# A two-layer decoder: Layer 1's context attention with weights multiplied in advance

**Profile.** The page is one execution under the profiler, slowest core; times in us unless marked ns, Lnnn a source line. Parts: engine busy times, 40 slices in busy tenths (PEclk is TensorE's granted clock), DMA queues, the critical chain, the costliest instruction groups (busy, mean ns, idle before and its releaser), DMA issues.

```text
span 1955.6 us, 45202 instructions
## 1 busy us (share of the span) xinstructions
PE 1670.2 (85%) x19209; PEld 1098.6 (56%) x19224; DVE 1118.8 (57%) x2310; ACT 896.6 (46%) x1641; POOL 230.8 (12%) x392
## 2 busy tenths in 40 slices
PE   4788888888635848999999999999999999999986
PEld 1454444554335734665675665665665665675663
DVE  6477777767542344376376367367367268268253
ACT  1454445544301214455455465365365465455442
POOL 0110011100143320011011011011011011011010
PEclk8999788888668879999999999999999999999997
DMA  7400000000074150000000000000010010000000
GB/s 273 167 22 23 28 14 27 22 23 16 8 155 60 36 176 4 20 17 12 19 18 12 18 19 12 5 32 12 3 34 12 3 35 12 3 3 4 4 2 6
DMA packets 51303, 66.95 MB, mean 34 GB/s; under 512 B 6599, under 2 KB 41905, under 8 KB 50243
## 3 DMA queue, kind: packets, MB, share of 16 engines
q1 hardware_dynamic: 47971, 60.23, 9.5%
q0 software_dynamic: 2560, 3.46, 1.9%
q10 hardware_dynamic: 576, 0.39, 0.1%
HBM read 41.73 MB, written 24.12 MB: 34 GB/s over the span
## 4 chain that ended last, share of the span: by engine, by line
PE 59%; DVE 21%; ACT 7%; issue 5%; another core or an unknown queue 3%; POOL 2%; DMA 1%; SPq 0%; DVEq 0%; ACTq 0%; PEldq 0%; POOLq 0%
PE psum L998 6%; PE psum L789 5%; PE psum L617 5%; PE psum L891 5%; DVE peak L1279 4%; PE psum L632 3%; PE psum L646 3%; ACT prob L1155 3%; PE psum L878 3%; DVE w_shared L1279 2%; PE psum L784 2%; PE psum L849 2%; PE psum L924 2%; DVE kx L1405 2%
## 5 line engine op out<-in xcount | busy, mean ns | idle before, releaser
L1155 ACT ACTIVATE prob<-psum 128x1024 f32<-128x1024 f32 (+1 forms) x352 | 322.5, 945 | 230.3 <-PE psum L832 77.7
L1279 DVE TENSOR_REDUCE w_shared<-psum 128x4 bf16<-128x1024 f32 x128 | 153.8, 1225 | 130.8 <-PE psum L686 69.6
L1279 DVE TENSOR_REDUCE peak<-psum 128x4 bf16<-128x1024 f32 (+1 forms) x160 | 190.0, 1218 | 29.2 <-PE psum L733 15.8
L1308 DVE TENSOR_TENSOR qt<-qt,psum 128x1024 f32<-128x1024 f32 x64 | 77.1, 1215 | 135.6 <-PE psum L978 135.6
L1452 POOL TENSOR_TENSOR rstd<-moments,eps 128x2 f32<-128x2 f32 x64 | 15.3, 239 | 1010.6 <-DVE moments L1196 1010.6
L617 PE MATMUL psum<-xt,w_late 128*128 128x256 f32 x512 | 130.6, 390 | 1.4 <-PEq L1051 0.6
L789 PE MATMUL psum<-qt,kt 64*128 64x256 f32 x1024 | 131.4, 376 | 0.0
L998 PE MATMUL psum<-w_late,qt 128*128 128x128 f32 x1024 | 127.1, 280 | 0.1
L998 PEld LDWEIGHTS psum<-w_late,qt 128*128 128x128 f32 x1024 | 121.4, 194 | 6.9 <-issue 5.9
L891 PE MATMUL psum<-prob,v_big 128*64 128x256 f32 x1024 | 124.2, 385 | 0.2 <-issue 0.2
L617 PEld LDWEIGHTS psum<-xt,w_late 128*128 128x128 f32 x512 | 90.7, 191 | 25.5 <-issue 9.8
(11 more groups left out here) (289 smaller groups left out, 3151.5 us busy)
## 6 DMA issues: line engine op xcount, KB each, us to landing
zd<-kx SPq DMA_DIRECT2D x24, 512.0 KB, 6.1
union<-zd SPq DMA_DIRECT2D x16, 768.0 KB, 4.4
xg<-union SPq DMA_DIRECT2D x16, 192.0 KB, 2.0
w_late<-in_w1T SPq DMA_DIRECT2D x1, 2816.0 KB, 13.1
kt<-in_w2T SPq DMA_DIRECT2D x4, 704.0 KB
union<-in_x SPq DMA_DIRECT2D x16, 128.0 KB, 2.2
union<-in_xT SPq DMA_DIRECT2D x16, 128.0 KB, 2.3
xtd<-x_out SPq DMA_DIRECT2D x16, 128.0 KB, 2.0
```

Source lines behind the costliest of these rows:

```text
L1155: nc.scalar.activation(prob_of[a][s][:, slot + 2 * i:slot + 2 * i + 2, 0:n], v.pair(step, i)[:, :, 0:n], ACT.Exp, scale=a.scale).then_inc( ...
L1279: nc.vector.tensor_reduce(dst, src, axis=AX.X, op=ALU.max).then_inc(v.free(step), 1)
L1308: tt(unit, unit, flat(v.pair(step)), ALU.mult).then_inc(v.free(step), 1)
```

**Old kernel.**

- time, median of 3 runs (lowest to highest): 1960.37 us (1958.85 to 1965.81)
- the profiled execution: its time, its span: 1957.42 us, 1955.6 us
- busy: PE, PEld, DVE, ACT, POOL: 1670.2, 1098.6, 1118.8, 896.6, 230.8 us
- share of PE, DVE, ACT in the span: 85%, 57%, 46%
- HBM read, written: 41.73 MB, 24.12 MB
- chain that ended last: PE, DVE, ACT: 59%, 21%, 7%

**Task.**

```python
def _L1_xattn_ref(x, context, Wq, Wk, Wv, Wo, bo):
    h, d = (16, 64)
    scale = d ** (-0.5)
    q = (x @ Wq).reshape(b, n, h, d).transpose(0, 2, 1, 3)
    k = (context @ Wk).reshape(b, -1, h, d).transpose(0, 2, 1, 3)
    v = (context @ Wv).reshape(b, -1, h, d).transpose(0, 2, 1, 3)
    sim = jnp.einsum('bhid,bhjd->bhij', q, k) * scale
    attn = jax.nn.softmax(sim, axis=-1)
    out = jnp.einsum('bhij,bhjd->bhid', attn, v)
...
x = _layernorm(x + _L1_xattn_ref(x, ctx_768, L1_xattn_Wq, L1_xattn_Wk, L1_xattn_Wv, L1_xattn_Wo, L1_xattn_bo), axis=-1)
```

**Change tried.** The scores of a head are x Wq_h (c Wk_h)^T, which is x (Wq_h Wk_h^T) c^T; its part of the output is P c (Wv_h Wo_h). The products Wk_h Wq_h^T and Wv_h Wo_h are made once, in a block of steps ("tables") after phase one's first partial iteration. A seventh stream of phase one (G: four KA, four VW) multiplies them with the contexts of two sequences at a time and stores the results in DRAM: for each sequence a (128 x 1024, "keys") and v (128 x 1024, "values", with Wo in them). Phase three loads both by sequence, 512 KB each. Its L1X has no Q, K and V; S and T multiply x itself (128 deep) with a; T's result has the keys of two heads on the partitions; P only sums; B scales the probabilities; W multiplies them with v. TURNS1, TURNS3 and AHEAD3 are new. A few semaphores are merged.

```diff
     elif a is L1X:
-        out = st("Q", 0, 1) + st("C", 0) + st("Q", 2, 3) + st("S", 0) + st("C", 1) + st("S", 1)
+        out = st("S", 0, 1)
...
+def fold_steps():
+
+    return [("KA", "X", 0, i) for i in range(4)] + [("VW", "X", s, i) for s in AB for i in range(2)]
...
-                      + tail_steps(L1, s, context_steps(L1X, s))
+                      + tail_steps(L1, s, [("CK", L1X, s, 0)])
...
-AHEAD1, AHEAD3 = (22, 17, 6, 0, 0, 0), (16, 25, 15, 15, 4, 4)
+AHEAD1, AHEAD3 = (22, 17, 6, 0, 0, 0, 0), (16, 23, 15, 15, 4, 4)
...
                 elif a is L1X:
                     for t in range(2):
-                        for c in range(4 * which, 4 * which + 4):
-                            for u in range(2):
-                                r, o = slice(64 * u, 64 * u + 64), 256 * t + (c % 4) * CTX
-                                last = mm(banks[:, u, o:o + CTX], qb[s][r, c, 128 * t:128 * t + 128], kxb[s][r, c, :],
-                                          start=(t == 0 and c % 4 == 0), stop=True, skip_group_check=True)
+                        last = mm(banks[:, t, :], xb[s][:, 128 * t:128 * t + 128], a_xb[s][:, 512 * which:512 * which + 512],
+                                  start=True, stop=True)
...
+                    for c, cols, x in chunks:
+                        both = flat(sel_h[:, 2 * c:2 * c + 2, :])[:, CTX:CTX + 128]
+                        mm(cols, both, shift_big[s], start=(x == 0), stop=False, skip_group_check=True)
+                    for c, cols, x in chunks:
+                        last = mm(cols, a_x[s][:, 128 * c:128 * c + 128], xt_x[s], start=False, stop=True,
+                                  skip_group_check=True)
...
-                    w = {L1: w1_o, L1X: w1x_o}[a]
+                    w = w1_o if a is L1 else vw_x[s]
...
+            elif kind == "KA":
+                if step[3] == 0:
+                    pe.wait_ge(y.fold_ctx_in, v.at(16, 16))
+                pe.wait_ge(*v.may_fill(step))
+                bank = v.bank(step)
+                for n in range(4):
+                    last = mm(bank[:, 128 * n:128 * n + 128], fold_of(4 * step[3] + n), flat(ctx_f[:, :, :]),
+                              start=True, stop=True)
+                last.then_inc(v.full(step), 1)
+            elif kind == "VW":
+                pe.wait_ge(*v.may_fill(step))
+                bank, c = v.bank(step), slice(4 * step[3], 4 * step[3] + 4)
+                for u in AB:
+                    last = mm(bank[64 * u:64 * u + 64, :].rearrange("p (c o) -> p c o", c=4), ctx_f[:, s, :], fold_v[u][:, c, :],
+                              start=True, stop=True)
+                last.then_inc(v.full(step), 1)
...
             elif kind == "CK":
-                dve.wait_ge(*v.drained(("K", a, s, 0)))
                 if a is L1X:
-                    nc.vector.tensor_copy(flat(kxb[s][:, :, :]), flat(kx[s])).then_inc(y.k16[s], 1)
-                else:
+                    dve.wait_ge(y.fold_in[s], v.at(32, 32))
+                    nc.vector.tensor_copy(a_xb[s], a_x[s]).then_inc(y.k16[s], 1)
...
+        def load_fold(sp, seq, s):
+            sp.dma_start(a_x[s], ad[bass.ds(seq * D, D), :]).then_inc(p3.fold_in[s], 16)
+            sp.dma_start(flat(vw_x[s]), vd[bass.ds(seq * D, D), :]).then_inc(p3.fold_in[s], 16)
...
+            elif kind == "W" and a is L1X and step[3] == 1 and more:
+                sp.wait_ge(*v.drained(("W", a, s, 0)))
+                load_fold(sp, seq + 2, s)
...
+        def tables_tensor(pe):
+            pe.wait_ge(w13_in, 16 * len(raws))
+            for b in (4, 5):
+                pe.wait_ge(p1.free[b], ledger["p1"].per[b] + 1)
+            for n, (what, raw, of, i) in enumerate(tables):
+                bank = psum[:, UNIT_BANK[4 + n % 2], :]
+                if n >= 2:
+                    pe.wait_ge(tables_out, n - 1)
...
+            pe.wait_ge(tables_out, len(tables))
...
             body(-1, (1,))
+            if prepare:
+                prepare(eng)
             for it in range(ITERS - 1):
```

More of the change, by code:

```diff
@@ L102, in phase1_streams @@
                         + ([("RL", "R", s, i) for i in range(4)] if s == 1 else []))
-    return [main(s) for s in AB] + [cross(s) for s in AB] + [router(s) for s in AB]
+    return [main(s) for s in AB] + [cross(s) for s in AB] + [router(s) for s in AB] + [fold_steps()]
 def early_steps(s):
@@ L119, in phase3_streams @@
     return [main(s) for s in AB] + [front(s) for s in AB] + [values(s) for s in AB]
[L122 to L126, removed]
-AHEAD1, AHEAD3 = (22, 17, 6, 0, 0, 0), (16, 25, 15, 15, 4, 4)
+TURNS1 = ("A B D A C G B A2 B A C B G D B C B A2 D2 C D2 B A C D G C B D C2 B D G A B C D B E D B A D E D C D A "
+          "G B F B F E G F A2 E B A2 E F A F2 G F B A2 B A F B A B A C B3 C G A C2 F")
+TURNS3 = ("B3 A3 B D2 A D A D A B D F A D A F B A B A B D A C D3 B C F A C B D A F A B3 C D A E A E B E C B3 D "
+          "A2 B2 A2 C B2 D C A C A C B C B2 C B A B A B A B E A B A D A C B2 A2 B A B A2 B2 A2 B A B A B C A B "
+          "A B2 A2 B A3 C B C A B4 A B3 A B A B2 A B A B2 A B A4 B A3")
+AHEAD1, AHEAD3 = (22, 17, 6, 0, 0, 0, 0), (16, 23, 15, 15, 4, 4)
 def interleaved(streams, turns, aheads):
@@ L135, in interleaved @@
     for turn in turns.split():
-        k = "ABCDEF".index(turn[0])
+        k = "ABCDEFG".index(turn[0])
         for _ in range(int(turn[1:] or 1)):
@@ L164, in fills @@
         if a is L1X:
-            return sums + ["O", "M"]
+            return sums
         return ["O"] if step[3] == 0 else []
@@ L290, in decoder_program @@
         w1_qkv = w_late[:, 0:3072]
-        w1x_q = w_late[:, 3072:4096]
-        w1x_k = w_late[0:DC, 4096:5120]
-        w1x_v = w_late[0:DC, 5120:6144]
+        a_x = [w_late[:, 3072:4096], w_late[:, 4096:5120]]
+        vw_x = [w_late[:, n:n + 1024].rearrange("p (c o) -> p c o", c=8) for n in (5120, 7168)]
         w1_o = w_late[:, 6144:7168].rearrange("p (c o) -> p c o", c=8)
-        w1x_o = w_late[:, 7168:8192].rearrange("p (c o) -> p c o", c=8)
         b1_v = w_late[:, 8192:9216]
@@ L322, in decoder_program @@
         x_out = pair("x_out", [128, 2, D])
-        ctx_t = pair("ctx_t", [DC, 2, CTX])
+        ctx_rows = pair("ctx_t", [128, 2, CTX])
+        ctx_t = [t[0:DC, :, :] for t in ctx_rows]
+        ctx_f = sb("ctx_f", [DC, 2, CTX])
         qt = pair("qt", [128, 8, T])
@@ L332, in decoder_program @@
         kx_ab = sb("kx", [128, 2, 512])
-        kx = [kx_ab[:, s, :].rearrange("p (c k) -> p c k", c=8) for s in AB]
+        a_xb = [flat(t[:, 0:4, :]) for t in kb]
+        xb = [t[:, 1, :] for t in qb]
+        xt_x = [t[:, 0, :] for t in qt]
+        shift_big = [flat(t[:, :, :]).bitcast(BF16) for t in ctx_rows]
         kxb = pair("kxb", [128, 8, CTX], BF16)
@@ L405, in decoder_program, with fold_of @@
         greatest = zeros[:, 2 * (CAP + T):2 * (CAP + T) + CAP]
+        raw_k, raw_v = [w_late[0:DC, n:n + 1024] for n in (0, 1024)]
+        raw_q = w_late[:, 2048:3072]
+        raw_o = w_late[:, 3072:4096].rearrange("p (c k) -> p c k", c=8)
+        turned_k, turned_v = [w_late[:, n:n + 768].rearrange("p (c k) -> p c k", c=8) for n in (4096, 4864)]
+        turned_q = w_late[:, 5632:6656].rearrange("p (c k) -> p c k", c=8)
+        fold_k = [flat(t).bitcast(FP32) for t in (qb[0][:, 2:8, :], qb[1][:, 2:8, :], kb[0][:, 4:8, :])]
+        fold_v = [t[0:DC, :, 384:512] for t in prob]
+        stages = [flat(kb[1][:, 4:8, :]).bitcast(FP32), union[0][:, 896:1408], union[1][:, 896:1408], w_late[:, 8448:8960]]
+        def fold_of(h):
+            n = 8 * (h // 8) + 4 * (h % 2) + h // 2 % 4
+            return fold_k[n // 6][0:DC, 128 * (n % 6):128 * (n % 6) + 128]
         psum = ctx.enter_context(nc.psum_tensor("psum", [128, 8, 512], FP32))
@@ L413, in decoder_program @@
         passed = sem("passed")
+        tables_full = sem("tables_full")
+        tables_out = sem("tables_out")
         class Sync:
@@ L435, in __init__ @@
                 if tag == "p1":
+                    self.ctx_in = n("ctx_in")
+                    self.fold_ctx_in = sem(f"{tag}_fold_ctx_in")
+                    self.fold_kept = sem(f"{tag}_fold_kept")
                     self.r_neg = n("r_neg")
@@ L443, in __init__ @@
                 else:
+                    self.fold_in = n("fold_in")
                     self.r_split = n("r_split")
@@ L533, in attn, with q_cast @@
             def attn(self, a, s):
[L534 to L539, removed]
+                first = lambda x: ("XT" if x is L1X else "Q", x, s, 0)
+                return self.count([first(x) for x in LAYERS[self.tag]], first(a))
+            def q_cast(self, a, s):
+                cast = lambda x: ("XT" if x is L1X else "C", x, s, 0)
+                return self.count([cast(x) for x in LAYERS[self.tag]], cast(a))
             def k_cast(self, a):
@@ L792, in tensor_step @@
                 elif a is L1X:
[L793 to L807, removed]
```

(133 more changed lines are left out.)

68 lines of the change are left out of this document (30 added, 38 removed).

**Estimate beforehand.** The prediction took phase three to be bound by TensorE (busy 574 of 600 us) and phase one not (321 of 390). It summed 1960 - 115 + 55 to 1900 us, range 1860 to 1945, with a chance of 0.87 for faster.

**Outcome.** The kernel now needs 3.1% less time.

The changed kernel takes 1899.7 us (median of 10 runs, 1892.9 to 1910.6), against 1960.4 us: the ratio is 0.969, 95% interval 0.966 to 0.972, so it is about 61 us faster. Its profiled execution took 1908.0 us, 8 us above its median.

What follows compares the result with a forecast made beforehand.

Steps and rivals of the forecast that it cites:

- Phase three shortens by about 115 us: Phase three: removing Layer 1's context queries, keys and values, net of new scores, makes it about 115 us shorter.
- 112 us less were forecast: Phase three: 210 us of TensorE's work leaves, scores of 65 and 27 us come in, net about 112 us.
- the removed values: Phase three: Layer 1's context values, 32 matmuls of 512 columns at 0.51 us for 256, priced at 33 us.
- nearly all on the path: Phase three: nearly all of the net 112 us of TensorE's work removed was claimed to lie on the path.
- I put phase one at 55 us longer: Phase one: the added stream and tables were set to lengthen it by 55 us.
- The mechanism named: Phase one: a stream that waits for no other fills much of 69 idle us; fewer pauses may hold a higher clock.
- 69 idle us: Phase one: TensorE busy 321 of 390 us, leaving 69 idle us, much of which the new stream should fill.
- 20 us of waits: Phase one: the tables stand in line once, each step waiting for a copy, some 20 us.
- The value products of phase one: Phase one: 64 added matmuls of 512 columns for the values, priced at 65 us.
- The key products: Phase one: 128 added matmuls of 128 columns for the keys, priced at 33 us.
- The strongest way to the other side: Phase one: idle time is latency the stream can't fill; some 135 us added, 1980 us in all; chance of slower 0.08.
- the loads of 1 MB for each sequence: Phase three: the new loads of 1 MB for each sequence fit, as DMA is busy 5% there.

**Why the time was forecast well and its terms were not.**

The main cause: TensorE's work on the products with the contexts (85 us) and on the tables (10 us) runs in phase one without lengthening it (529.4 us against 530.4), and phase three, with 81 us less of TensorE's busy time, is 56 us shorter (1176.9 us against 1232.7). Neither is had in full without the new orders, the fixed strings in which the steps of the streams take turns. With phase three's steps in the order of before the changed kernel took 1941.0 us, with phase one's steps in the order of before 1924.4 us. The phases follow each other, so both old orders together should cost 41 + 25 us, an estimate of 1966 us, no better than the kernel before (1960.4). That combination was not run.

That the total came out (forecast 1900 us, measured 1899.7) is luck: it was added up from two terms that were wrong by nearly the same amount, 59 and 56 us by the profiles.

- **"Phase three shortens by about 115 us."** It shortened by 56 us in the profiles, from 1232.7 to 1176.9. This step failed, in two places.

  The amount of work was put too high: 112 us less were forecast, and TensorE's busy time fell by 81 us, in the order of before by 75. About 16 us of the gap is the removed values. The forecast priced them at 33 us, one matmul after the other. The two of a pair, which write different halves of the partitions, ran at the same time, so the two rows of 17.2 us are the same 17 us. The rows, and one pair in the timeline of the kernel before:

```profile
L653 PE MATMUL psum<-w_late,ctx_t 96*64 96x512 f32 x32 | 17.2, 618 | 0.0
L652 PE MATMUL psum<-w_late,ctx_t 96*64 96x512 f32 x32 | 17.2, 618 | 0.0
...
799.24 0.64 PE L652 MATMUL psum<-w_late,ctx_t 96*64 96x512 f32 x1
799.25 0.64 PE L653 MATMUL psum<-w_late,ctx_t 96*64 96x512 f32 x1
```

  In the order of before, some of the rest is that groups which stayed took longer, the spread matmuls 45.2 us instead of 37.4, at a granted clock of 0.96 in the phase against 0.98.

  The larger failure is "nearly all on the path", read from TensorE being busy 574 of 600 us. A matmul that stands between a result and the step that waits for it is busy time, but taking it away brings the wait to light. With the old order the phase was 12 us shorter for those 75 us; idle time ahead of the matmuls that spread the reciprocal sums rose from 12.0 to 61.9 us, 49.6 of it for VectorE's reciprocals. Matmuls put back at that place (58 us) cost 31 us there, where only one of the two sequences had the wait to put them in, and 53 us in the new order, which has no such wait left (1.2 us). The new order shortened the phase by the other 44 us, mainly by having the next sequences' key and value projections in that place.

- **What was still lost in phase three.** TensorE's busy time fell by 81 us (1155.2 to 1074.1) and the phase by 56, so its idle time rose by 25 us. One stretch of each iteration, where the last attention of both sequences runs (the one inside Layer 1's feed-forward part), is now thin. Windows of 10 us of the changed kernel, in one iteration:

```profile
1310.00:1320.00 10.00, 7.81 (x88) 4.37 (x88) 7.12 (x14) 6.21 (x12) 1.46 (x2) 1.00 0.13 52
1320.00:1330.00 10.00, 7.74 (x62) 4.70 (x65) 5.76 (x11) 3.52 (x6) 1.60 (x3) 0.67 0.10 29
1330.00:1340.00 10.00, 9.14 (x102) 4.43 (x99) 6.01 (x9) 4.64 (x7) 0.00 (x0) 0.99 0.01 2
```

  TensorE is busy 7.8 of 10 us, then the clock falls to a mean of 0.67 between its levels of 1.2 and 2.4 GHz, and matmuls there take longer: the transposed scores of that attention went from 35.0 to 42.3 us in all. The kernel before was at 1.00 from 1200 to 1800 us. That cost stands in the busy time; the 25 us of idle time are waits. Ahead of three groups of that attention idle time rose from 5.0 to 30.0 us in all, each time until VectorE was done. Their rows in phase three, and those of the transposed scores, before and then after:

```profile
L849 PE MATMUL psum<-qt,kx 32*128 32x256 f32 x512 | 35.0, 390 | 0.0
L970 PE MATMUL psum<-ident,vx 128*128 128x128 f32 x32 | 7.3, 310 | 1.8 <-DVE vx L1317 1.8
L601 PE MATMUL psum<-ident,x_norm 128*128 128x128 f32 x32 | 6.8, 294 | 2.5 <-DVE x_norm L1204 1.9
L755 PE MATMUL psum<-neg_ident,peak 128*32 128x128 bf16 x128 | 4.7, 224 | 0.7 <-DVE peak L1279 0.7
...
L854 PE MATMUL psum<-qt,kx 32*128 32x256 f32 x512 | 42.3, 456 | 0.0
L956 PE MATMUL psum<-ident,vx 128*128 128x128 f32 x32 | 7.2, 307 | 8.4 <-DVE vx L1318 8.4
L629 PE MATMUL psum<-ident,x_norm 128*128 128x128 f32 x32 | 7.0, 300 | 11.8 <-DVE x_norm L1211 11.8
L768 PE MATMUL psum<-neg_ident,peak 128*32 128x128 bf16 x128 | 5.2, 244 | 9.8 <-DVE peak L1281 9.8
```

  No run tried to fill these waits.

- **"I put phase one at 55 us longer."** It was not longer: 529.4 us against 530.4, with 95 us of TensorE's work more (45 us for the keys, 40 for the values, 10 for the tables). The mechanism named (work that waits for no other stream fills idle time, and a TensorE that pauses less may hold a higher clock) was right, its size was not. The forecast took 69 idle us from a window that ended at 440 us; phase one runs to 551 us and had 116. The 55 us were set, not added up: its own terms, 112 us of work and 20 us of waits less 69 us, give 63. Idle time fell from 116 to 76 us, so TensorE's busy time rose by 40 us only. Of the other 55 us, 38 are groups of before that took less time (their rows add up to 493.8 us before and 455.5 after), the granted clock having risen from 0.85 to 0.95, and some 17 us are matmuls of different groups that overlap. The forecast gave the clock no amount. With the added stream's matmuls cut to 16 columns (62 us less of its work) the clock of phase one was 0.90, its length 530.3 us and the whole 1909.5 us: leaving the work out gains nothing. What sets the length of phase one in its place was not looked for. The Trainium skill, "TensorE: Matmul & The Clock Gate", section "What's actually happening", says that the slow clock is the default and that activity releases it. The trace agrees: 0.85 without the stream (0.84 with the new order alone), 0.95 with it.

- **The order's part in phase one.** The forecast said that the stream would fill idle time because it waits for nothing in other streams, and gave the order no part. With the old order and the stream's steps at equal distances phase one was 553.6 us, 24 us longer, and the whole 25 us slower. The new order alone, in the kernel before, made phase one 5 us shorter in the profile and the whole 13 us faster (1946.9 us). So about half of what the new order gains in phase one, more by the profiles, comes from where it puts the new steps. "Perfetto Trace Analysis" of the Trainium skill, section "Optimization Strategy", says that where the most-contended engine changes over time, interleaving the regimes may help. The trace shows a neighbouring case and not this one: TensorE is the busiest engine in both phases of the kernel before (414 of 530 us, then 1155 of 1233), and the work moved to the phase in which it waits more.

- **Prices.** The value products of phase one were priced at 65 us from matmuls of the full width and measured 40: the two of a step write different halves of the partitions, and their busy time overlaps (707 ns of mean against 0.31 us each of busy time, 40.0 us over 128), as with the removed values. The key products were priced at 33 us and measured 45, the tables 14 and 10.

- **The strongest way to the other side**, that phase one could not take the stream and the time came out at 1980 us, did not come about. Its sum was a little low: 112 us at a clock of 0.90 are 124, with the tables' 20 us 144 and not 135, so about 1990 us.

- **Transfers.** The forecast that the loads of 1 MB for each sequence fit in phase three held. HBM reads and writes grew from 66 to 99 MB, and DMA in phase three from 0.05 to 0.08 of its engines' time. In phase three neither TensorE nor VectorE has a wait in the trace that a transfer ended.

One question stays open: what the new order of phase three would give the kernel before. It cannot be given as it stands. There Layer 1's context attention keeps its queries in the tile that the next sequences' early queries write to, and that order brings those forward. The change removed this hold as it removed the queries.

**What to carry to other kernels.**

A busy engine is not proof that each of its instructions costs its length: before work is removed, look what the removed steps stand in front of, and plan what goes in their place. Work that waits for no other stream can be worth moving to a phase where TensorE pauses, even in equal amount: here it ran in the pauses, and the clock stayed up for the work around it. When steps go, look again at the whole order: tiles that they held may have been what fixed the places of the others.

**What was not expected of the hardware.**

Adding work to TensorE made the rest of its work shorter: with 95 us more of matmuls its busy time in phase one rose by 40 us, and the rows of the other groups fell by 38 us, with the mean granted clock going from 0.85 to 0.95. Two matmuls that write different halves of the partitions ran at the same time, as in the pair of 0.64 us shown above, so the busy times of their rows do not add up. In phase three the reverse was seen: pauses of TensorE to 7.8 of 10 us once in an iteration were followed by a stretch at a mean clock of 0.67, where the kernel before had been at 1.00 from 1200 to 1800 us.
